# Leaving out thirteen TensorE matmuls on zeros in a four-layer graph network

**Profile.** One profiled execution on the slowest core, in us unless ns is written; L12 is line 12 of the kernel. 1 busy time (PEld: TensorE's weight loads), 2 busy tenths in 40 slices (PEclk: granted clock), 3 DMA queues, 4 the chain that ended last, 5 costly groups with the idle time before them and its releaser, 6 DMA issues.

```text
span 110.9 us, 1967 instructions
## 1 busy us (share of the span) xinstructions
PE 102.9 (93%) x729; PEld 82.9 (75%) x729; DVE 80.0 (72%) x201; ACT 66.6 (60%) x144; POOL 27.2 (25%) x26
## 2 busy tenths in 40 slices
PE   5969799989999999999799999999999999989990
PEld 2336585547449996777799998889999988869890
DVE  2899993698999363997968698994563859953241
ACT  4764068999928831499999605778934576422200
POOL 2000000049700000000044940179940019800000
PEclk9999999999999999999999999999999999999999
DMA  2999999500064000000000000000000000000014
GB/s 70 286 368 372 361 381 386 208 4 3 0 199 182 0 0 6 0 0 0 0 0 0 6 0 0 0 0 6 0 3 0 6 0 0 0 0 0 0 49 146
DMA packets 5001, 8.43 MB, mean 76 GB/s; under 512 B 1152, under 2 KB 1408, under 8 KB 4992
## 3 DMA queue, kind: packets, MB, share of 16 engines
q1 hardware_dynamic: 4704, 7.79, 20.2%
q10 hardware_dynamic: 288, 0.52, 1.3%
HBM read 7.79 MB, written 0.52 MB: 75 GB/s over the span
## 4 chain that ended last, share of the span: by engine, by line
PE 60%; DVE 25%; ACT 8%; issue 3%; DMA 2%; ACTq 0%; DVEq 0%
PE bank L785 15%; PE bank L851 5%; PE bank L990 5%; PE bank L998 5%; PE bank L1023 5%; PE bank L768 4%; PE bank L889 3%; DVE dst_hot L477 3%; DVE src_hot L477 3%; ACT w_l L366 3%; PE bank L817 3%; PE bank L958 3%; ACT w_l L374 2%; PE bank L806 2%; DVE h_low L471 2%
## 5 line engine op out<-in xcount | busy, mean ns | idle before, releaser
L246 POOL TENSOR_TENSOR w_low<-w_l,w_high 128x512 fp32r<-128x512 f32 x12 | 16.3, 1355 | 34.1 <-ACT w_high L343 22.4
L785 PE MATMUL bank<-src_w,dst_hot 128*128 128x256 bf16 x136 | 23.7, 275 | 0.0
L785 PE MATMUL bank<-src_hot,dst_hot 128*128 128x256 bf16 x68 | 18.7, 275 | 0.0
L302 ACT ACTIVATE src_w<-src_hot,ew_lo 128x256 bf16<-128x256 bf16 x34 | 15.1, 564 | 0.0
L785 PEld LDWEIGHTS bank<-src_w,dst_hot 128*128 128x128 bf16 x136 | 13.1, 96 | 2.2
L768 PE MATMUL bank<-dst_hot,src_hot 128*128 128x256 bf16 x68 | 9.1, 283 | 2.0 <-DVE src_hot L477 1.9
L768 PEld LDWEIGHTS bank<-dst_hot,src_hot 128*128 128x128 bf16 x68 | 6.4, 99 | 6.0 <-DVE src_hot L477 4.4
L366 ACT ACTIVATE w_l<-prod,tu 128x256 f32<-128x256 f32 x16 | 7.1, 495 | 2.1 <-DVE zmax L618 2.1
L251 POOL TENSOR_TENSOR mat_low<-cnt_mean,mat_high 128x512 fp32r<-128x512 f32 x1 | 1.3, 1283 | 27.0 <-ACT mat_high L399 27.0
L958 PE MATMUL bank<-wx,probs 128*128 128x65 f32 x64 | 7.8, 270 | 0.0
L785 PEld LDWEIGHTS bank<-src_hot,dst_hot 128*128 128x128 bf16 x68 | 7.0, 102 | 1.1
(11 more groups left out here) (188 smaller groups left out, 239.2 us busy)
## 6 DMA issues: line engine op xcount, KB each, us to landing
w_l<-in_w SPq DMA_DIRECT2D x1, 1024.0 KB, 8.2
w_l<-in_ws SPq DMA_DIRECT2D x1, 1024.0 KB, 12.0
probs<-in_ws_T SPq DMA_DIRECT2D x1, 1024.0 KB, 12.5
w_l2l<-in_wl_T SPq DMA_DIRECT2D x1, 1024.0 KB, 11.5
w_l<-in_w_T SPq DMA_DIRECT2D x1, 1024.0 KB, 13.4
w_l<-in_wr_T SPq DMA_DIRECT2D x1, 1024.0 KB, 5.3
rows_s<-in_rows SPq DMA_DIRECT2D x1, 794.0 KB, 9.7
x<-in_x ACTq DMA_DIRECT2D x2, 256.0 KB, 3.1
```

The source lines that it names most:

```text
L246: nc.gpsimd.tensor_tensor(w_part[1][:, k], raw[:, k], w_part[0][:, k].bitcast(F32), ALU.subtract).then_inc(S[low_ok], 1)
L302: last = nc.scalar.activation(src_w[2][:, g, :, i], src_hot[:, g, :, i], ACT.Copy, scale=ew_lo32[:, 2 * g + i:2 * g + i + 1])
L785: last = nc.tensor.matmul(halves(2)[:, half, :], dst_hot[:, e // 2, half * P:(half + 1) * P, e % 2], src_w[part][:, e // 2, :, e % 2], sta ...
```

**Old kernel.**

| | us |
|---|---|
| median of three runs | 113.16 (113.11 to 114.82) |
| the profiled execution's own time | 112.71 |
| its span in the profile | 110.9 |
| TensorE matmul (PE) busy | 102.9 |
| VectorE (DVE) busy | 80.0 |
| ScalarE (ACT) busy | 66.6 |
| GpSimd (POOL) busy | 27.2 |
| the thirteen matmuls on zeros, busy | 5.2 |

**Reference program.**

```python
edge_index = jnp.stack([src, dst])
h = jnp.maximum(_layernorm(x, axis=-1), 0.0)
x = x + _L0_gnn_ref(h, edge_index, L0_gnn_W, L0_gnn_b, L0_gnn_diffusion_weights)   # three diffusion steps with the 0/1 adjacency
h = jnp.maximum(_layernorm(x, axis=-1), 0.0)
x = x + _L1_gnn_ref(h, edge_index, L1_gnn_Ws, L1_gnn_Wb, L1_gnn_a_w, L1_gnn_a_b)   # attention, 8 heads of 64
h = jnp.maximum(_layernorm(x, axis=-1), 0.0)
x = x + _L2_gnn_ref(h, edge_index, L2_gnn_W_l, L2_gnn_b_l, L2_gnn_W_r, L2_gnn_gamma, L2_gnn_beta)  # mean of neighbours, batch norm
h = jnp.maximum(_layernorm(x, axis=-1), 0.0)
x = x + _L3_gnn_ref(h, edge_weight, L3_gnn_weight, src, dst)                       # weighted sum of neighbours
```

**Modification.** The helper and its four calls are taken out; nothing else is moved.

```diff
-            def keep_warm(b, n):
-
-                pe.wait_ge(S["zeros_ok"], 1)
-                for _ in range(n):
-                    nc.tensor.matmul(bank[b][:], zeros[:, 0:P], zeros[:], start=True, stop=True)
-
             def count_edges(c):
...
-            keep_warm(7, 6)
             count_edges(0)
-            keep_warm(7, 3)
             count_edges(1)
-            keep_warm(7, 3)
             count_edges(2)
             count_edges(3)
...
             weigh_edges(23, ET)
-            keep_warm(3, 1)
             
 
             aggregate_T(3, (4, 5), "agg3_pe")
```

**After the run.** New time over old: 1.0056, so slower.

The changed kernel is slightly slower: a ratio of 1.0056 to the kernel before, 95% interval 1.0032 to 1.0081, which is 0.63 us on 113.08 us. The medians of 20 runs each are 113.95 us (112.83 to 114.87) and 113.08 us (112.78 to 114.82); the ratio leaves out executions more than 1.5% above the fastest of their kernel, two of before and five of the changed kernel, so it is smaller than that of the medians.

What follows compares the result with a forecast made beforehand. VectorE was taken to bound the kernel at the start, TensorE the chain from 12.20 us. Removal gaining about 0 and slow pace costing 0.35 us gave 113.5 us, between 112.9 and 114.9.

Steps and rivals of the forecast that it cites:

- Step 1: Dummies at the start and the thirteenth near 98.8 us lie in waits; their removal gains about 0.
- Step 2: First counts: without dummies the high pace starts near 11.9 us, and the kernel's end moves by 0.35 us.
- Step 3: Low level lasts until 16.4 us, through third large count group, ending 2.4 us late: 115.6 us; over 2% slower 0.13.
- The step that failed: At TensorE's start: what the removal can take away is the pace; 0.35 us, with nothing later taking it up.

**Why the prediction was right in its outcome and incomplete in its cause.**

The forecast was 113.5 us, 0.35 us more than the 113.16 us known then, and no difference beyond 2%. Measured were 113.95 us and a ratio of 1.0056 (1.0032 to 1.0081), 0.63 us. The direction and the range held; the sum lacked its largest term. That the total came so near is partly luck, since the term that was forecast gave perhaps 0.1 us of the 0.63 us.

**The main cause** of the measured outcome lies behind the last instruction: in most executions of the changed kernel a 16 KB packet of instructions lands after all else, and the measured time runs until it has landed. Of the time, the part outside the span from first to last instruction rose from a mean of 1.83 us (54 executions, timed with the experiments) to 2.36 us: 0.53 us of the 0.63 us. When the changed kernel was timed again it was 0.64 us of 1.05 us. It comes in steps: 1.7 to 1.9 us in some executions, 2.4 to 3.1 us in 20 of 26, with the five included that the ratio leaves out.

That the packet's landing is the long end is shown by two traces of such executions. The sixth packet begins 1.8 us behind the span in both and is the last record of the trace, at 2.75 and 3.14 us behind the span, and the time outside the span is 2.52 and 2.90 us, as much apart as the two landings. The last semaphore record lies 2.04 us behind the span in both, within the 1.90 to 2.05 us of nine executions with a short end. So the engines are not done later; what became longer is the time until the packet has landed. In the kernel before the same packet begins at 105.4 us, inside the span.

That the shortened stream of TensorE's instructions, thirteen matmuls and their weight loads fewer, moves the packet there is supported most firmly by runs on one chip. The kernel before had a long end in none of 14 executions and the changed kernel in 5 of 6. A kernel with the twelve big dummies kept at the start, and the thirteenth and twelve matmuls in its middle left out, had one in 4 of 8, although its span was that of before. In another session, on another chip, thirteen tiny matmuls of 8 columns, put at the end of the program or in the old places, left the part outside the span at 1.8 us in all of 24 executions, and the packet inside the span in both traces, although the first counts were as slow as in the changed kernel; the changed kernel was not timed beside them.

**Step 1, the removal itself gains nothing.** It held. The dummies, the matmuls on zeros, lie in waits for VectorE's tiles, and without them TensorE idles there: 4.49 us before its first count. The thirteenth, near the end, is worth nothing that shows either: with it alone left out the ratio was 0.9992 (0.9968 to 1.0016).

**Step 2, the slow pace.** The level is read from the matmuls: counts of 256 columns follow one another at 0.208 us (the 1.2 GHz level) or 0.114 us (2.4 GHz). The granted clock of 1.00 throughout, on which the forecast remarked, is no measurement of the first microseconds: the trace of before has no record of the clock ahead of 5.88 us, where the high pace begins. The forecast put the rise without dummies near 11.9 us and its cost at 0.35 us. In six traces without big dummies at the start the rise lies between 11.5 and 13.0 us, by the clock's first record in five of them and by the counts alone in the profiled trace of the change, which has no such record. In five of the six the distance from the landing of the edges to the first layer-0 transpose, 10.91 us before, grew by 0.04, 0.20, 0.32, 0.63 and 0.85 us, 0.41 us in the mean (in the sixth the edges' weights landed late, at 4.80 us, and held VectorE up). The mean spans say the same: 0.34 us and 0.28 us longer with tiny dummies, 0.41 us when the changed kernel was timed again. In the first timing, by subtraction, it is only about 0.1 us (0.63 less 0.53). So the term was sized well as a mean, while one execution may pay almost nothing or more than twice as much. Big dummies are no warrant of the high pace either: in one trace with all twelve of them at the start the rise came at 10.24 us, and the distance was 0.21 us longer.

The Trainium skill, TensorE: Matmul & The Clock Gate, section "The HAM clock gate (the "warmup" mystery)", states two levels of 1.2 and 2.4 GHz and a point of transition that moves from run to run. The traces agree on both, with 0.208 and 0.114 us for 256 columns and a rise anywhere between 11.5 and 13.0 us.

**Step 3, the strongest rival**, a low pace lasting to 16.4 us for 115.6 us, did not come: the counts from 15.24 us on take 1.52 us for 12, which is the high pace.

**The step that failed** is the claim that the pace is what the removal can take away. The sum ran over the span alone. The measured time of before is 1.8 us longer than its span (112.71 against 110.9 us), and its page lists six instruction packets; the forecast took the part outside as fixed, and it grew by 0.53 us.

**What stays open.** It is not shown why one kernel has long and short ends in turn: a trace of the changed kernel with a short end has no sixth packet at all. Nor is it shown whether anything on the chip waits for the packet, or whether it is only counted in the time because its record comes last. Nor is it shown why a kernel of equal length, with its twelve dummies kept and its cut at the very end, had a short end in all of its four executions. The changed kernel was not timed beside that kernel, nor beside those with tiny matmuls, so a difference between the chips is not ruled out for those runs.

**What to carry to other kernels.**

Compare the span with the time before explaining a difference of half a per cent: what a span does not show can be the larger part. Then look for the last record of the trace: here it was a packet of instructions, behind all work. Big dummy matmuls in the waits of a slow start were worth 0.1 to 0.4 us of span here, and the same number with 8 columns did not bring the high pace. Where a small edit of TensorE's program moves the time without moving the span, put a few tiny matmuls behind its last one (13 of them took 0.48 us here), time both kernels on the same chip, and see whether the difference goes.

**What the runs showed of the hardware that was not expected.**

The measured time of an execution ended with the last record of its trace, even where that was a packet of instructions that landed 0.71 or 1.10 us after the last semaphore record.

With thirteen matmuls of 8 columns behind the end of all other work the ratio to the kernel before was 1.0023 (1.0000 to 1.0047), against 1.0056 (1.0032 to 1.0081) without them, and the mean time outside the span 1.81 us against 2.36 us. The two intervals overlap and the two kernels were not timed together, so that these matmuls make the kernel faster is not shown by the ratios.

The granted clock reads 1.00 in stretches where the matmuls ran at the low pace. The windows view of the changed kernel (us, then busy time of PE, PEld, DVE, ACT and POOL, the granted clock, DMA share, GB/s) for the slow stretch and the one behind it:

```profile
...
7.00:9.50 2.50, 1.98 (x10) 1.37 (x11) 2.50 (x3) 0.39 (x2) 0.00 (x0) 1.00 1.00 365
...
12.20:15.00 2.80, 2.80 (x27) 2.44 (x25) 2.80 (x5) 0.00 (x0) 0.00 (x0) 1.00 1.08 370
...
```

At 1.00 in both, 10 matmuls began in 1.98 busy us and 27 in 2.80 us. This trace has no record of the clock at all, and in the other ten traces the first record lies 4.55 to 13.02 us behind the span's start, where the pace changes; what lies ahead of it reads as 1.00. The spacing of the matmuls tells the level there, the granted clock does not.
